# Attention batch loop: a dense unit kept whole between the two heads' transposes, masks of both heads first on VectorE

**Profile.** The page is one execution under the profiler, slowest core; times in us unless marked ns, Lnnn a source line. Parts: engine busy times, 40 slices in busy tenths (PEclk is TensorE's granted clock), DMA queues, the critical chain, the costliest instruction groups (busy, mean ns, idle before and its releaser), DMA issues.

```text
span 4165.8 us, 90535 instructions
## 1 busy us (share of the span) xinstructions
PE 3957.3 (95%) x34816; PEld 2534.4 (61%) x34816; DVE 3431.2 (82%) x6174; ACT 2777.7 (67%) x5002; POOL 1055.6 (25%) x1541
## 2 busy tenths in 40 slices
PE   5999999999999999999999999999999999999997
PEld 3665666656666566665656656566565666656564
DVE  6888888888888888888888888888888888888877
ACT  5776766657666676766767667676676766667664
POOL 3114123140321303213041230412314032130313
PEclk9999999999999999999999999999999999999999
DMA  4013031130311303012030211303113031120401
GB/s 132 10 19 57 13 56 24 19 60 10 58 22 23 57 10 60 20 26 54 12 63 16 49 30 17 61 12 57 24 19 59 10 58 22 26 54 10 62 17 29
DMA packets 232907, 149.77 MB, mean 36 GB/s; under 512 B 148129, under 2 KB 180897, under 8 KB 232481
## 3 DMA queue, kind: packets, MB, share of 16 engines
q1 hardware_dynamic: 232480, 143.99, 18.5%
HBM read 109.84 MB, written 34.08 MB: 35 GB/s over the span
## 4 chain that ended last, share of the span: by engine, by line
PE 74%; DVE 16%; issue 5%; another core or an unknown queue 2%; DMA 2%; ACT 1%; DVEq 0%; POOL 0%; SPq 0%; POOLq 0%
PE ps_f L429 24%; PE ps_t L397 20%; PE ps_o L411 16%; PE ps_s L383 12%; DVE ps_s L544 6%; DVE pt L535 3%; PE ps_t L469 2%; ACT probs L785 1%; DVE q_lo L577 1%; DVE x_st L610 1%; DVE o_t L569 1%; DVE o_st L590 1%; DMA inv_rows<-inv_sum 1%; DVE norm_t L599 1%
## 5 line engine op out<-in xcount | busy, mean ns | idle before, releaser
L772 ACT ACTIVATE pt<-ps_t 128x512 f16<-128x512 f32 x2048 | 1135.1, 596 | 943.3 <-PE ps_t L397 893.9
L544 DVE CUSTOM_DVE_ANT_0 ps_s<-ps_s,mask,score_scale 128x1024 f32<-128x1024 f32 x1024 | 1316.6, 1286 | 239.9 <-PE ps_s L383 233.5
L535 DVE SCALAR_TENSOR_TENSOR pt<-ps_t,pt 128x512 f16<-128x512 f32 x2048 | 1312.7, 682 | 2.0 <-ACT pt L772 1.9
L397 PE MATMUL ps_t<-ident,probs 128*128 128x128 f32 x8192 | 1157.0, 282 | 123.9 <-DVE pt L535 122.9
L397 PEld LDWEIGHTS ps_t<-ident,probs 128*128 128x128 f32 x8192 | 869.8, 141 | 577.8 <-issue 506.0
L785 ACT ACTIVATE probs<-ps_s,neg_max 128x1024 f32<-128x1024 f32 x1024 | 1142.4, 1116 | 84.1 <-DVE neg_max L544 81.2
L884 POOL TENSOR_TENSOR ot_lo<-o_f,ot_hi 128x256 f16<-128x256 f32 x256 | 171.5, 670 | 2366.3 <-ACT ot_hi L778 2259.9
L411 PE MATMUL ps_o<-pt,v 128*64 128x256 f16 x12288 | 768.3, 275 | 0.6 <-DVE o_f L551 0.6
L411 PEld LDWEIGHTS ps_o<-pt,v 128*64 128x64 f16 x12288 | 631.1, 110 | 172.0 <-issue 93.0
L383 PE MATMUL ps_s<-k_hi,q_lo 64*128 64x512 f16 x2048 | 393.9, 381 | 7.0 <-ACT probs L785 7.0
L429 PE MATMUL ps_f<-ht_lo,w_hi 128*128 128x512 f16 x1012 | 384.9, 380 | 10.1 <-DVE o_t L569 8.1
(11 more groups left out here) (108 smaller groups left out, 4045.1 us busy)
## 6 DMA issues: line engine op xcount, KB each, us to landing
xt<-in_x SPq DMA_DIRECT2D x128, 256.0 KB, 3.1
w_stage<-in_x SPq DMA_DIRECT2D x32, 1024.0 KB, 16.0
inv_b<-inv_rows SPq DMA_DIRECT2D x512, 64.0 KB, 3.5
out<-xt SPq DMA_DIRECT2D x120, 256.0 KB
pt<-in_adj SPq DMA_DIRECT2D x2, 2048.0 KB, 10.2
inv_rows<-inv_sum SPq DMA_DIRECT2D x256, 2.0 KB
w_stage<-in_L_gnn_w_qkv SPq DMA_DIRECT2D x4, 768.0 KB, 8.4
out<-w_stage SPq DMA_DIRECT2D x8, 256.0 KB
```

The source lines that it names most:

```text
L397: last = nc.tensor.transpose(ps_t[:, half, i, :], probs[:, h, t * P:(t + 1) * P], ident[:])
L535: nc.vector.scalar_tensor_tensor(out=pt[:, c, 1, h, tiles, col:col + P], in0=ps_t[:, half, :, :], scalar=P_SCALE, in1=pt[:, c, 0, h, tiles ...
L544: nc.vector.tensor_tensor_reduce(ps_s[:, h, :], ps_s[:, h, :], mask[:, j, :], score_scale[:], HUGE, ALU.add, ALU.min, neg_max[:, h:h + 1]) ...
L772: nc.scalar.activation(pt[:, c, 0, h, half * 4:half * 4 + 4, col:col + P], ps_t[:, half, :, :], ACT.Copy, scale=P_SCALE).then_inc(pt_high, 1)
```

**Starting point.**

| what | before |
| --- | --- |
| median of 3 runs | 4169.44 us (4163.16 to 4174.89) |
| profiled execution, its time and its span | 4167.64 us, 4165.8 us |
| TensorE busy | 3957.3 us (95%) |
| VectorE busy | 3431.2 us (82%) |
| ScalarE busy | 2777.7 us (67%) |
| chain that ended last | TensorE 74%, VectorE 16%, issue 5% |
| L544 mask and maximum, VectorE | 1024 times, mean 1286 ns |
| L535 low halves of the transposed, VectorE | 2048 times, mean 682 ns |
| L785 exponential, ScalarE | 1024 times, mean 1116 ns |
| L772 high halves of the transposed, ScalarE | 2048 times, mean 596 ns |
| TensorE clock granted | 0.997 of full speed |

**Reference program.**

```python
h = relu(layernorm(x))                        # x is (16, 1024, 512), no gamma or beta here
q, k, v = split(h @ w_qkv)                    # w_qkv is (512, 1536)
attn = q @ k.T * 64 ** -0.5                   # (16, 8, 1024, 1024)
attn = softmax(where(adj == 0, -inf, attn))   # adj is (1024, 1024)
o = merge_heads(attn @ v) @ w_proj + b_proj
out = x + o + layernorm(o) * gamma + beta
```

**Change tried.** The unit is done whole between the two heads' transposes. VectorE masks both heads before the first head's low halves, and reads the unit in its own slot, between the low halves of the two heads; standardising follows one slot earlier. ScalarE makes the unit's high halves between the two exponentials and copies the second head's transposes behind the second exponential. The exponentials have two buffers, the second in a part of w_stage that is free. The next batch's input is transposed one tile a slot, in slots 20 to 27, through ps_f, behind the values. Reciprocals are taken once for two slots, and the order of units, loads, stores and the two reciprocal DMAs within a slot shifts.

```diff
--- before.py
+++ after.py
@@ -46,14 +46,14 @@
 
 
 SLOT = (
-    (("qk", 0, 3), 0), (("proj", 2), -1), (("qk", 1, 0), 0), (("proj", 3), -1),
-    (("qk", 1, 1), 0), (("proj", 4), -1), (("qk", 1, 2), 0), (("proj", 5), -1),
+    (("proj", 2), -1), (("qk", 0, 3), 0), (("proj", 3), -1), (("qk", 1, 0), 0),
+    (("proj", 4), -1), (("qk", 1, 1), 0), (("proj", 5), -1), (("qk", 1, 2), 0),
     (("proj", 6), -1), (("qk", 1, 3), 0), (("proj", 7), -1), (("qk", 2, 0), 0),
     (("qk", 2, 1), 0), (("qk", 2, 2), 0), (("qk", 2, 3), 0), (("v", 1, 0), 0),
     (("v", 1, 1), 0), (("v", 1, 2), 0), (("v", 1, 3), 0), (("qk", 3, 0), 0),
-    (("qk", 3, 1), 0), (("qk", 3, 2), 0), (("qk", 3, 3), 0), (("qk", 0, 0), 1),
-    (("qk", 0, 1), 1), (("qk", 0, 2), 1), (("v", 0, 0), 1), (("v", 0, 1), 1),
-    (("v", 0, 2), 1), (("v", 0, 3), 1), (("proj", 0), 0), (("proj", 1), 0),
+    (("qk", 3, 1), 0), (("qk", 3, 2), 0), (("qk", 3, 3), 0), (("v", 0, 0), 1),
+    (("qk", 0, 0), 1), (("qk", 0, 1), 1), (("v", 0, 1), 1), (("v", 0, 2), 1),
+    (("qk", 0, 2), 1), (("v", 0, 3), 1), (("proj", 0), 0), (("proj", 1), 0),
 )
 assert len(SLOT) == SLOTS
 
@@ -62,12 +62,12 @@
     (("qk", 1, 1), 0), (("qk", 1, 2), 0), (("qk", 1, 3), 0), None, None, None,
 )
 
-HT_AT = {21: 0, 22: 2, 23: 4, 24: 6}
+HT_AT = {20 + t: t for t in range(TILES)}
 
 STATS_AT = {12 + t: t for t in range(TILES)}
 
-LOAD_AT = {28: (0, 0), 29: (1, 0), 30: (2, 0), 31: (3, 0), 3: (4, -1), 5: (5, -1), 6: (6, -1), 8: (7, -1)}
-STORE_AT = {1: 0, 2: 1, 4: 2, 6: 3, 8: 4, 10: 5, 11: 6, 13: 7}
+LOAD_AT = {22: (0, 0), 23: (1, 0), 24: (2, 0), 25: (3, 0), 2: (4, -1), 4: (5, -1), 5: (6, -1), 7: (7, -1)}
+STORE_AT = {1: 0, 2: 1, 3: 2, 5: 3, 7: 4, 9: 5, 11: 6, 13: 7}
 
 
 def unit_at(s, first, last):
@@ -124,7 +124,7 @@
         k_lo = sb("k_lo", [P, 2, N], F16)
 
         v = sb("v", [P, 2, 2, TILES, 2 * P], F16)
-        probs = sb("probs", [P, 2, N], F32)
+        probs_even = sb("probs_even", [P, 2, N], F32)
         pt = sb("pt", [P, 2, 2, 2, TILES, 2 * P], F16)
         ot_hi = sb("ot_hi", [P, PAIRS, N], F16)
         ot_lo = sb("ot_lo", [P, PAIRS, N], F16)
@@ -150,11 +150,13 @@
 
 
         x_next = w_stage[:].rearrange("p k n -> p (k n)")[:, 0:TILES * D].rearrange("p (t n) -> p t n", t=TILES)
+
+        probs = (probs_even[:], w_stage[:].rearrange("p k n -> p (k n)")[:, TILES * D:].rearrange("p (h n) -> p h n", h=2))
         wo_stage = v[:, 1].rearrange("p e t n -> p (e t n)").bitcast(F32).rearrange("p (k n) -> p k n", k=KT)
         w_abs = ot_lo[:].rearrange("p a n -> p (a n)").bitcast(I32)
 
         w_qkv_abs = [tile.rearrange(axes).bitcast(F32)[:, 0:3 * D] for tile, axes in (
-            (ot_hi[:], "p a n -> p (a n)"), (ot_lo[:], "p a n -> p (a n)"), (probs[:], "p h n -> p (h n)"),
+            (ot_hi[:], "p a n -> p (a n)"), (ot_lo[:], "p a n -> p (a n)"), (probs_even[:], "p h n -> p (h n)"),
             (v[:, 0], "p e t n -> p (e t n)"))]
         w_part = sb("w_part", [P, KT], F32)
         w_top = sb("w_top", [P, 2], F32)
@@ -303,7 +305,7 @@
 
             def turn_sums(n):
 
-                sp.wait_ge(inverted, 2 * n + 2)
+                sp.wait_ge(inverted, n + 1)
                 since(sp, inv_back, 32 * (n - 1))
                 with nc.allow_non_contiguous_dma("one element for each row"):
                     sp.dma_start(inv_rows[n % 2].rearrange("h (s p) -> p (h s)", p=P),
@@ -321,11 +323,6 @@
                 if first:
                     sp.wait_ge(w_ready, KT)
                 for s in range(SLOTS):
-                    n = (b * SLOTS + s) // 2
-                    if s % 2 == 0 and n >= 1:
-                        turn_sums(n - 1)
-                    if s % 2 and n >= 1:
-                        spread_sums(n - 1)
                     if s in STORE_AT and not first:
                         store(b - 1, STORE_AT[s])
                     if s in LOAD_AT:
@@ -337,6 +334,12 @@
                             sp.wait_ge(done["ht"], count(("ht", TILES - 1), b))
                         for half in range(2):
                             load_x_next(b if last else b + 1, half)
+                    n = (b * SLOTS + s) // 2 - 1
+                    if n >= 0:
+                        if s % 2 == 0:
+                            turn_sums(n)
+                        else:
+                            spread_sums(n)
 
             for t in range(RING):
                 sp.dma_start(xt[:, t, :], x_tiles[t]).then_inc(x_loaded[t], 16)
@@ -384,17 +387,15 @@
                                                     start=(i == 0), stop=(i == 2))
                 last.then_inc(scores_ready, 1)
 
-            def transposes(g, h, ht_last=None):
+            def transposes(g, h):
 
                 m = 2 * g + h
                 pe.wait_ge(exp_ready, m + 1)
                 for half in range(2):
                     since(pe, pt_ready, 2 * m - 1 + half)
-                    if ht_last is not None:
-                        pe.wait_ge(read["ht"], ht_last + half)
                     for i in range(4):
                         t = half * 4 + i
-                        last = nc.tensor.transpose(ps_t[:, half, i, :], probs[:, h, t * P:(t + 1) * P], ident[:])
+                        last = nc.tensor.transpose(ps_t[:, half, i, :], probs[g % 2][:, h, t * P:(t + 1) * P], ident[:])
                     last.then_inc(transposed, 1)
 
             def values(b, w, c, part):
@@ -474,27 +475,24 @@
                 for s in range(SLOTS):
                     g = b * SLOTS + s
                     behind = s > 0 or not first
-                    ht = None if last else HT_AT.get(s)
                     here = unit_at(s, first, last)
                     if first and s == SLOTS - 2:
                         pe.wait_ge(w_ready, KT + 1)
                     scores(b, s)
-                    ht_before = None if last else HT_AT.get(s - 1)
                     if behind:
-                        transposes(g - 1, 0, None if ht_before is None else (b + 1) * TILES + ht_before + 1)
+                        transposes(g - 1, 0)
                     if here:
-                        do(here[0], 0, 2, b + here[1], before, ps_f[:])
+                        do(here[0], 0, 1, b + here[1], before, ps_f[:])
                     if behind:
                         transposes(g - 1, 1)
-                    if here:
-                        do(here[0], 1, 2, b + here[1], None, ps_f[:])
-                    if ht is not None:
-                        for i in range(2):
-                            pe.wait_ge(pt_ready, 2 * (2 * (g - 1) + 1) + i + 1)
-                            h_transposes(b + 1, ht + i, x_next[:, ht + i, :], ps_t[:, i].rearrange("p a n -> p (a n)"))
+                    values_of(b, s, first)
                     if here:
                         before = (here[0], b + here[1])
-                    values_of(b, s, first)
+                    if s in HT_AT and not last:
+                        t = HT_AT[s]
+                        pe.wait_ge(read[before[0][0]], count(*before))
+                        h_transposes(b + 1, t, x_next[:, t, :], ps_f[:])
+                        before = (("ht", t), b + 1)
 
             pe.wait_ge(ident_ready, 1)
             for t in range(TILES):
@@ -521,11 +519,12 @@
 
         @block.vector
         def _(dve):
-            def invert_sums(g):
-
-                dve.wait_ge(exp_ready, 2 * g + 2)
-                since(dve, inv_out, 16 * (g // 2 - 1))
-                nc.vector.reciprocal(inv_sum[:, g // 2 % 2, :, g % 2], row_sum[:, g % RING, :]).then_inc(inverted, 1)
+            def invert_sums(n):
+
+                dve.wait_ge(exp_ready, 4 * n + 4)
+                since(dve, inv_out, 16 * (n - 1))
+                nc.vector.reciprocal(inv_sum[:, n % 2].rearrange("p h s -> p s h"),
+                                     row_sum[:, 2 * n % RING:2 * n % RING + 2, :]).then_inc(inverted, 1)
 
             def low_transposed(g, h, j, chunk):
                 c, col = j // 2 % 2, j % 2 * P
@@ -615,31 +614,29 @@
             def batch(b, first, last):
                 for s in range(SLOTS):
                     g = b * SLOTS + s
-                    prior = unit_before(s, first, last)
+                    here, prior = unit_at(s, first, last), unit_before(s, first, last)
                     behind = s > 0 or not first
                     j, chunk = (s - 1) % TILES, b * (SLOTS // 2) + (s - 1) // 2
-                    if behind:
-                        invert_sums(g - 1)
                     if s % 2 and g >= 5:
                         scale_heads((g - 5) // 2)
-                    if prior:
-                        take(prior[0], b + prior[1], ps_f[:])
+                    mask_and_max(g, 0, s % TILES, first and s < TILES)
+                    mask_and_max(g, 1, s % TILES, first and s < TILES)
+                    if behind:
+                        low_transposed(g - 1, 0, j, chunk)
+                    if here:
+                        take(here[0], b + here[1], ps_f[:])
```

(33 more changed lines are left out.)

**After the run.** Run time went down by 1.7%.

| what | before | after |
| --- | --- | --- |
| median | 4169.36 us | 4096.80 us (4089.78 to 4104.42, 4 runs) |
| ratio to before | | 0.9827, 95% interval 0.9804 to 0.9849 |
| profiled span | 4165.8 us | 4095.0 us |
| TensorE busy | 3957.3 us | 3917.6 us |
| chain that ended last | TensorE 74%, VectorE 16% | TensorE 84%, VectorE 7% |

A forecast was written before the change was run, and what follows sets the result against it. TensorE was taken to bound the kernel where nothing goes wrong. 4169 - 38 - 98 + 77 = 4110, less a few us for fewer late reciprocals, gave 4107 us, 8 in 10 between 4050 and 4170.

The forecast's parts named there:

- One switch less between unit and transposes: In slots with a unit: the whole unit saves one switch to the transposes, 0.08 us over some 475 slots, about -38 us.
- Four fifths of the listed 122.9 us of waits for low halves go: TensorE's transposes: more time for VectorE, projection units apart and next batch's transposes off the shared bank remove waits, -98 us.
- The burst: Around 2158 us: VectorE stood 3.21 us for broadcast reciprocals, then TensorE 1.30 us before the second head's transposes.
- Both masks ahead of the low halves cost 0.3 us in each odd slot: Odd slots: head scaling precedes the masks, earlier low halves come later; 0.3 us new wait in each of 256, +77 us.
- The rival: one chain through ScalarE bounds every slot: Chain from unit through second exponential to first low halves: 0.4 us wait in 512 slots, +205 us, near 4235; slower 0.15.

**Why the prediction was right, and where its steps were off.**

The forecast was 4107 us (4050 to 4170), faster; the kernel took 4096.8 us, 72.6 us less than before. The direction and the main step, more time for VectorE's low halves, were right. That the sum came so close is in part luck: one term had a cause that doesn't exist, one was too large, and one had its cost in the wrong slots.

The main cause of the gain is that the unit stands whole between the two heads' transposes, which gives VectorE time to finish the low halves that the second transposes wait for. In the kernel before they waited 0.20 us for them in every slot and more in odd slots. The unit moved alone shortens transposes plus unit from 4.68 to 4.49 us; in the kernel after it is 4.59 us, 45 us less over 497 slots, and 63 us of further waits in odd slots became 3. Moving the unit alone made the kernel slower (4233.5 us), so the gain also needs ScalarE's new order or the exponentials' second buffer; no run takes these two apart. Two costs stand in the kernel after. Both masks ahead of the first low halves cost 80 us: with the masks apart again the kernel took 4016.9 us. And stores issued 0.4 us behind the reciprocals' DMA cost 61 us: with the stores a slot earlier it took 4036.1 us. The kernel before had such stores too, so this is not a price of the change alone.

- **One switch less between unit and transposes, 0.08 us in 475 slots, -38 us.** The pace fell by 45 us, but not for this reason; that the size is near is luck. The prediction took the second transposes, 0.29 us behind the last matmul where matmuls follow one another in 0.21, for the price of a switch, and held that TensorE waits for no engine in such a slot. It does. In each of 469 slots of the kernel before, these transposes start 0.15 us after VectorE's first low halves are done, and with the unit moved alone, where the low halves are done about 1 us earlier, the transposes follow the last matmul in 0.22 us, as matmuls do. The wait was 0.07 us before the transposes and 0.13 us inside them. The whole unit takes all of it, 99 us over 497 slots, and the two masks put 0.11 us back, 55 us.
- **Four fifths of the listed 122.9 us of waits for low halves go, -98 us.** Time above the regular pace fell by 43 us, from 164 to 121. The prediction treated these waits as one kind, short of time for VectorE, and there were two. Over 14 batches 63 us lay in odd slots whose scores were signalled in time, and of these 3 us are left. Another 77 us lay in 32 odd slots in which TensorE's signal for the scores came late, nearly all of them behind a store issued 0.4 us after the reciprocals' DMA. The kernel after has 82 us of that kind in 48 even slots, since its stores stand in odd slots and seven of them, not five, follow such a DMA at 0.4 us. The burst that the prediction read as VectorE standing 3.21 us for the broadcast reciprocals was of this kind: the scores signal was 1.7 us late there as well, with a store 0.42 us behind the reciprocals' DMA. That the next batch's transposes left the shared bank gained nothing on the kernel before, 67 us there and 71 us after; but with the unit moved alone they stayed in that bank and waited 59 us in it, a cost that the change avoids. How much the spacing of the projection units brought wasn't tried.
- **Both masks ahead of the low halves cost 0.3 us in each odd slot, +77 us.** The total was right, 80 us measured, and the place was wrong. Nothing regular is left in odd slots: the head scaling fits into time that VectorE has free, and the first mask starts 0.25 us after the transposes there. The cost is 0.11 us in all 497 slots with a unit, 55 us, since the second half of the transposes needs the second half of the low halves; 8 us in 11 slots without a unit; and the rest in larger waits where a signal is late. The prediction took ScalarE's steps end to end in the slot, and so had VectorE finish too late.
- **The rival: one chain through ScalarE bounds every slot, 4235 us.** It did not in this kernel. With only the unit moved, and ScalarE's order and the single buffer kept, a chain through ScalarE does bound it, with the scores held back 0.47 us a slot by the second exponential: 4233.5 us. That this is near 4235 is chance: that figure was for the whole change, with 0.4 us of wait in each slot.

**What to carry to other kernels.**

A step from one kind of work to another that looks like the price of a switch can be a wait that stands in every slot: hold it against the end of the work that it needs, and against a kernel in which that work is done early. The whole unit is worth 99 us of pace here in such waits, but by itself it made the kernel 64 us slower, because another engine's order then bounds the loop. A wait inside a group of instructions is in no list of waits; compare the time from one group's start to the next between the two kernels. When waits keep their sum but change slots, ask what moved with them, the DMAs too.

**What the runs showed of the hardware that I had not expected.**

In the kernel after, a DMA of 512 elements of 4 bytes to memory took 8.2 us (median of 121) until the DMA behind its signal went out, with nothing issued between, and 9.8 us (median of 75) with a 256 KB store 0.4 us behind it. For 64 KB read from the same memory into SBUF the median from issue to landing was 3.2 us. The Trainium skill, "DMA: Bandwidth & Descriptors", section "Specifications", says that below 512 bytes a transfer does a read-modify-write; no run here shows whether that makes the 8 to 10 us.

With the pair in flight, signals from TensorE to other engines came up to 2.8 us late and then together, while TensorE's own instructions went on at their pace. Moving the stores took the summed lateness from 79 to 8 us. That the pair causes it is shown by that run and by the kernel before, where the stores of slots 11 and 13, 9.2 us or more behind the reciprocals' DMA, were followed by no late signal; by what path a DMA holds another engine's signals stays open.
